# Moving the issue of the row-maxima transfers from SyncE to ScalarE

### What is the reference?

```python
qh = qp.reshape(b, lq, 16, 8).transpose(0, 2, 1, 3)
kh, vh = ...                                   # the same for k and v, lv = 512
scores = jnp.einsum('bhqd,bhkd->bhqk', qh, kh) / jnp.sqrt(8.)
p = softmax(scores, axis=-1)                   # subtracts the maximum of each row
attn = jnp.einsum('bhqk,bhkd->bhqd', p, vh)
```

### What does the change do?

SyncE's `stack_maxima` goes away. ScalarE's `max_rows` now waits for its own copy and for the two query transfers into the same slices, and issues the transfer itself.

```diff
-            def stack_maxima(u):
-                b, quad = unit(u)
-                sp.wait_ge(m7_read, use["maxima", u] + 1)
-                sp.dma_start(qst[TERMS:P:SLOTS, 2 * quad:2 * quad + 2, b, :], nmp[:, u % 2, :]).then_inc(d_nm[u], 16)
-
             stack_keys(0)
             stack_queries(0, range(NPAIR))
-            stack_maxima(0)
             stack_keys(1)
-            stack_maxima(1)
             stack_queries(1, range(0, 4))
-            stack_maxima(2)
             stack_queries(1, range(4, NPAIR))
-            for u in range(3, UNITS):
-                stack_maxima(u)
...
                 nc.scalar.activation(nmp[:, u % 2, :], ps[0:4 * HD2, M7, 0:S], ACT.Copy).then_inc(m7_read, 1)
+
+                b, quad = unit(u)
+                act.wait_ge(m7_read, use["maxima", u] + 1)
+                for pair in (2 * quad, 2 * quad + 1):
+                    act.wait_ge(d_qst[b * NPAIR + pair], 16)
+                act.dma_start(qst[TERMS:P:SLOTS, 2 * quad:2 * quad + 2, b, :], nmp[:, u % 2, :]).then_inc(d_nm[u], 16)
```

### What did one profiled run look like?

One profiled execution on the slowest core, in us unless ns is written; L12 is line 12 of the kernel. 1 busy time (PEld: TensorE's weight loads), 2 busy tenths in 40 slices (PEclk: granted clock), 3 DMA queues, 4 the chain that ended last, 5 costly groups with the idle time before them and its releaser, 6 DMA issues.

```text
span 154.8 us, 3154 instructions
## 1 busy us (share of the span) xinstructions
PE 127.3 (82%) x1108; PEld 78.1 (50%) x1108; DVE 119.7 (77%) x303; ACT 80.3 (52%) x176; POOL 44.0 (28%) x85
## 2 busy tenths in 40 slices
PE   0188894586793798999998997999999998799962
PEld 0055563344170333434444353545778796588861
DVE  6544697856967987989999668656589998999983
ACT  3022722600523377879887876787453653564610
POOL 8260001000163220210221211433344652454530
PEclk9999999855559569999999999999999999999999
DMA  5999205835000574400000000000000000010001
GB/s 141 320 381 329 62 0 93 175 62 83 0 4 0 111 166 71 74 7 4 4 4 0 6 4 4 0 0 4 2 2 0 0 4 0 0 34 2 0 4 34
DMA packets 8256, 8.49 MB, mean 55 GB/s; under 512 B 809, under 2 KB 6321, under 8 KB 8241
## 3 DMA queue, kind: packets, MB, share of 16 engines
q1 hardware_dynamic: 7952, 7.47, 19.7%
q10 hardware_dynamic: 288, 0.82, 1.7%
HBM read 4.75 MB, written 0.26 MB: 32 GB/s over the span
## 4 chain that ended last, share of the span: by engine, by line
PE 49%; DVE 28%; ACT 7%; issue 5%; DMA 4%; SPq 4%; POOL 1%; DVEq 0%; ACTq 0%; POOLq 0%
PE ps L1010 9%; PE ps L967 6%; PE ps L1025 5%; PE ps L983 5%; PE ps L1044 4%; PE ps L1028 4%; DVE big L730 4%; SPq L256 4%; DVE big L711 3%; DVE xbo L741 3%; DVE m L749 3%; PE ps L857 3%; DMA xs<-x 3%; PE ps L881 2%; DMA qst<-nmp 2%
## 5 line engine op out<-in xcount | busy, mean ns | idle before, releaser
L749 DVE TENSOR_REDUCE m<-ps 128x2 f32<-128x1024 f32 x32 | 38.4, 1222 | 5.3 <-PE ps L967 4.8
L453 ACT ACTIVATE pT<-ps 128x512 f32<-128x512 f32 x64 | 34.7, 597 | 8.5 <-PE ps L983 8.3
L313 POOL TENSOR_TENSOR big<-big 128x256 f32<-128x256 f32 x32 | 25.0, 782 | 33.3 <-DVE big L714 33.3
L967 PE MATMUL ps<-kst,qst 64*128 64x512 bf16 x64 | 20.7, 452 | 3.6 <-DVE m L749 2.7
L1025 PE MATMUL ps<-xnT,wexp 128*128 128x256 f32 x64 | 20.2, 398 | 1.7 <-DVE big L711 1.7
L983 PE MATMUL ps<-qst,kst 64*128 64x256 bf16 x128 | 20.8, 286 | 0.9 <-ACT pT L453 0.8
L1010 PE MATMUL ps<-pT,vaug 128*32 128x256 f32 x256 | 20.9, 399 | 0.0
L478 ACT ACTIVATE big<-ps,bup 128x256 f32<-128x256 f32 x32 | 15.0, 469 | 10.6 <-PE ps L1028 10.3
L482 ACT ACTIVATE big<-big 128x256 f32<-128x256 f32 x32 | 13.2, 414 | 11.6 <-DVE big L711 11.0
L1028 PE MATMUL ps<-xnT,wexp 128*128 128x256 f32 x64 | 19.0, 379 | 0.0
L1044 PE MATMUL ps<-wexp,big 128*128 128x128 f32 x128 | 17.1, 279 | 1.3 <-DVE xbo L741 1.3
(11 more groups left out here) (128 smaller groups left out, 155.1 us busy)
## 6 DMA issues: line engine op xcount, KB each, us to landing
wexp<-gu SPq DMA_DIRECT2D x1, 2048.0 KB, 11.5
kst<-kparts SPq DMA_DIRECT2D x16, 128.0 KB, 3.2
qst<-qparts SPq DMA_DIRECT2D x16, 64.0 KB, 2.4
ctx_sb<-ctxT ACTq DMA_DIRECT2D x1, 512.0 KB, 5.0
w<-pack SPq DMA_DIRECT2D x1, 412.0 KB, 5.6
w<-pack ACTq DMA_DIRECT2D x1, 290.0 KB, 3.7
xs<-x SPq DMA_DIRECT2D x2, 128.0 KB, 4.5
out<-xbo SPq DMA_DIRECT2D x2, 128.0 KB, 1.9
```

The lines of the kernel that those rows point to most:

```text
L313: nc.gpsimd.tensor_tensor(gu3[:, n % 2, :], g1[:, n % 2, :], u3[:, n % 2, :], ALU.mult).then_inc(gu3_ready, 1)
L453: nc.scalar.activation(pT2[:, g % RING, 1 - k:4:2, :], psb(4 + k).rearrange("p (j q) -> p j q", j=2), ACT.Exp, scale=float(HD2) ** -0.5).t ...
L749: nc.vector.tensor_reduce(m2[:, qt, 2 * pair:2 * pair + 2], ps[:, s2_bank(g):s2_bank(g) + 2, :], AX.X, ALU.max, negate=True).then_inc(m2_r ...
L967: last = mm(psb(s2_bank(g) + s), qst[half, pair, b, qt * P:(qt + 1) * P], kst[half, pair, b * SK:(b + 1) * SK], start=True, stop=True)
```

### How long did it take before?

| what | value |
|---|---|
| time, median of 3 | 156.4 us (156.32 to 157.08) |
| profiled execution | 156.57 us, of which the span is 154.8 us |
| PE busy | 127.3 us (82%) |
| DVE busy | 119.7 us (77%) |
| ACT busy | 80.3 us (52%) |
| POOL busy | 44.0 us (28%) |
| mean granted TensorE clock | 0.923 of full speed |
| `qst<-nmp`: eight transfers, 16.0 KB each | 1.8 us from issue to landing, median in 35 to 115 us |

### What was expected?

TensorE was taken to pace the cross-attention, with ScalarE having only 3.2 us of slack. From 156.4 us, less 0.9 for the saved wait, plus 1.8 for issues reaching TensorE, came 157.3 us, range 155.4 to 158.8.

### Faster or slower?

The kernel now needs 3.6% more time.

| what | before | changed |
|---|---|---|
| time, median (lowest to highest), 4 runs each | 156.51 us (156.32 to 157.08) | 160.97 us (160.20 to 162.39) |
| profiled execution, its span | 156.57, 154.8 us | 161.73, 159.3 us |
| ACT busy | 80.3 us | 80.4 us |
| ScalarE's idle time before the exponentials | 8.5 us | 13.8 us |

The changed kernel is slower by 3.56%, ratio 1.0356 with an interval of 1.0296 to 1.0415, or 4.46 us. Executions of one kernel in this study ran at mean granted TensorE clocks from 0.90 to 0.96, so beside the times the text reads distances inside the stretch that every kernel ran at full clock.

What follows compares the result with a forecast made beforehand.

Steps and rivals of the forecast that it cites:

- That TensorE paces the stretch and ScalarE feeds it: Cross-attention, 58.8 to 81.0 us: TensorE busy throughout at full clock, ScalarE 19.02 of 22.20 us, its exponentials freeing TensorE's banks.
- Direction: Whole kernel: slower, 157.3 us from 156.4; chances: slower by over 0.5% 0.43, within 0.5% 0.32, faster by over 0.5% 0.25.
- some 0.3 us of each issue should reach TensorE: Behind ScalarE's copy: with 0.33 us free before the next exponential, part of each issue delays TensorE, 1.8 us for six units.
- The price on ScalarE, 0.6 us each: Eight issues in ScalarE's own order: each estimated at 0.6 us, including the wait for its own copy and lost overlap.
- The 3.2 us of slack in the stretch: ScalarE, 58.8 to 81.0 us: 3.2 us of slack, coming in pieces; about four issues would take 2.4 us of it.
- Six such units: Cross-attention units whose issue delays TensorE: six at some 0.3 us each, adding 1.8 us.
- I put nothing down for that: Start: the second half's keys leave earlier and may collide with the first row of maxima; no time was counted.
- The 0.9 us saved on the second row: Second row of maxima: its transfer lands near 56.7 us, before TensorE wants it, removing TensorE's 0.92 us wait once.

Runs made afterwards that it cites:

- the issue without a wait: Kernel before, SyncE issuing all eight rows, plus one unused transfer issued by ScalarE behind its copy in units 2 to 7, no wait added there; 156.45 us, ratio 1.0030.

### Why the kernel became slower, and where the prediction failed

The main cause: in every unit but the first ScalarE waited for its own copy to end, then spent 0.54 us on issuing the transfer, and only then began the exponential that frees the bank for TensorE's next scores. From the copy's end to that exponential passed 0.68 us, and TensorE, which sets the pace there, lost it whole: a unit took 6.18 us, not 5.52. With the rows of the last six units issued by SyncE again the kernel took 157.08 us, and with the issue kept on ScalarE but moved behind the exponentials of its step 156.06 us, against 160.97 for the change and 156.5 before. With ScalarE's waits alone, and every issue on SyncE, a unit took 5.54 to 5.55 us in the stretch at full clock.

Point by point:

- That TensorE paces the stretch and ScalarE feeds it: right. Direction: right. The predicted 157.3 us was far off, and its range (to 158.8) missed.
- The failed step: "some 0.3 us of each issue should reach TensorE", 1.8 us for six. The price on ScalarE, 0.6 us each, was about right (0.66 of added delay: 0.68 us from copy to exponential, 0.02 before). But the whole of it, 0.66 us, reached TensorE. The 0.3 came from one copy of the kernel before, at 65.62 us, where ScalarE had 0.33 us to spare ahead of the next exponential. At the next two it had 0.02 us each; the first of them:

```profile
71.45 0.37 ACT L469 ACTIVATE nmp<-ps 32x256 bf16<-32x256 f32 x1
71.84 1.08 ACT L453 ACTIVATE pT<-ps 128x512 f32<-128x512 f32 x2
```

- So the change cost 0.34 us in the one unit that had the pause, close to the 0.3 predicted, and 0.65 to 0.66 us in each of the three behind it. The 3.2 us of slack in the stretch lie elsewhere, as in the pause of 0.56 us later in the unit, which is 0.56 us after the change too: it gives nothing back of what TensorE has lost by then. It does take the issue when the issue is moved behind the exponentials; it was 0.33 us then.
- "Six such units" left one out. The row of the second unit, too, was now issued ahead of an exponential that TensorE waited for, and this cost 0.65 us: the two matmuls around that wait start 0.90 us apart, before 0.25.
- "I put nothing down for that", for the early keys: wrong. With SyncE freed from the first row, the keys left 2.4 us earlier, the first row took 3.4 us to land, not 1.8, and TensorE started 0.87 us later. Holding the keys until that row had landed gave 0.8 us back (160.18).
- The 0.9 us saved on the second row: the wait did go away (the row landed at about 56.9 us with nobody waiting). It does not show in the time, since in the profiled execution the clock rose some 3 us later than before and the same work took 0.76 us longer. With the issue moved behind the exponentials and the keys held, the kernel took 155.58 us, 0.58% under the one before with an interval of 0.03 to 1.14%. In its trace the first output turn is where it was (62.63 against 62.52 us), as 1.23 us for the later clock stand against the 0.92 us of the wait and a start 0.2 us earlier.
- The sum, with what the two traces show, before against changed: + 0.87 for the first row, + 0.65 for the second unit's issue, - 0.92 for the wait, + 0.76 for the clock, and + 3.12 for the next five units, as read at their output turns (0.81, 0.34, 0.66, 0.66, 0.65), make + 4.48. The last output turn is 4.45 us later, and the medians differ by 4.46. The eighth unit lost 0.77 us as well, but these came back by the next turn, in the expert stage. Putting the last six rows back on SyncE gained 3.9 us by the medians; some 0.5 us of that lay ahead of those issues in the two traces.

The Trainium skill, page "DMA: Bandwidth & Descriptors", section "Rules for kernel authors", says that spreading transfers over several issuing engines saves only the issue time of a sequencer. The runs agree: SyncE was spared 0.53 to 0.87 us for each row, ScalarE paid 0.54 to 0.60, and a row took 1.8 us from issue to landing in the median before and after. The section "Queues, rings and completion order" of that page of the Trainium skill says that each DMA engine takes turns between the queues that have work. No run here shows the turns themselves; what the traces show agrees, since the first row, on ScalarE's queue with nothing else in it, still took 3.4 us beside SyncE's keys and 1.8 us without them.

What stays open: what makes the granted clock rise at about 57 us in one execution and at 60 in another, and whether the change has a part in it; no run isolated it.

### What carries over to other kernels?

Before an issue is given to a computing engine, look at which instruction comes behind it and who waits for that one; the engine's busy share says nothing of it. Read the pause there in several units, as one of them can be the exception. An issue that had to wait for the engine's own last result cost its whole length here, and 0.1 us more, so put a few independent instructions between the result and the issue, as far as the transfer's deadline allows. And when a queue loses a wait, ask which large transfers now leave earlier and what small, urgent one they will meet.

### What was unexpected of the hardware?

- ScalarE's issue of a transfer and its computing can overlap: the issue without a wait ran from 64.77 to 65.28 beside the copy from 64.76 to 65.13, and a unit took 5.75 us; behind a wait for the copy an issue of 0.54 us was fully exposed, and a unit took 6.18. The waits alone gave 5.54, the kernel before 5.52.
- A transfer of 16 KB on a queue with nothing else in it took 3.4 us when 128 KB transfers of another queue were under way, and 1.8 us when they were held.
